# A decoder block on eight cores: query scale from a bound, input transposed by token halves, the step's floor on GpSimd, single tiles on the whole array, and a new order of work

## What was changed

- The scale of M no longer comes from the norm of the product M, but from a bound, the product of the norm of Wk and that of Wq with its bias; their squares are taken by ScalarE as the weights land, and two sums over the partitions go to banks of their own.
- The transposed input lies in PSUM by halves of the tokens and no longer by halves of the channels; taking it, its low half and the query products go half by half. The first sequence's high halves are both taken by ScalarE.
- In the last stage `step` is max(amax, floor)/7 with floor = least x sqrt(var + eps) from GpSimd, and `qinv` is its reciprocal; rstd cancels, and enters again in `qs`.
- Single tiles run the context product against the contexts of two sequences or a doubled one (128 columns), and their gated product sums over 128 rows, scaled by a half.
- Unit 0's result is written by VectorE as that of the others; the ScalarE copy and the GpSimd addition are gone.
- The queues of all engines are in a new order.

```diff
 def unit_rstd(k, u):                       # GpSimd
-    ins = tensor_tensor(rstd[k][u], var[k][u], mhalf, ALU.pow)
+    ins = tensor_tensor(rstd[k][u], var[k][u], mhalf, ALU.pow)   # var times by = least^2 for k == 2
+    if k == 2:
+        link(ins)
+        ins = tensor_tensor(floor[u], var[k][u], rstd[k][u], ALU.mult)
...
-def add_residual(u):
-    nc.gpsimd.tensor_tensor(yout..., yrow..., x3..., ALU.add)
...
-def bias_norm(): ...                       # ScalarE
-def m_norms():
-    for kc in range(KC):
-        act.wait_ge(m_psum, kc + 1)
-        activation(wv_sq[:, kc, :], M_PART[kc], ACT.Square, accum_out=redm[:, kc:kc + 1])
+def weights_norms():
+    activation(bias_sq[:], bq_sb, ACT.Square, accum_out=sqb[:, 0:1])
+    act.wait_ge(ld_wk, 16)
+    activation(tern_p[:], wk_sb[:], ACT.Square, accum_out=sqk[:, 0:1])
+    act.wait_ge(ld_wq, 16)
+    activation(wf_abs[:], wq_sb[:], ACT.Square, accum_out=sqq[:, 0:1])
...
 def m_scales():                            # VectorE
-    dve.wait_ge(m_total, 1)
+    dve.wait_ge(k_total, 1)
+    link(tensor_scalar(norm_k[:], K_TOTAL, W_MIN, None, ALU.max))
+    dve.wait_ge(q_total, 1)
+    link(tensor_scalar(norm_m[:], Q_TOTAL, W_MIN, norm_k[:, 0:1], ALU.max, ALU.mult))
...
-def input_hi(b, halves):
-    for kc in halves: ... xT_hi[b][:, kc, :] <- bank(b, kc)[:]
+def input_hi(b, h):
+    cols = slice(h * H, (h + 1) * H)       # H = 256 tokens
+    ... xT_hi[b][:, :, cols] <- bank(b, h)[:].rearrange("p (k t) -> p k t", k=KC)
...
 def gated(u):
-    tensor_tensor(gated_h[u][:], place_b(u)[0:n * F, 0:P], gel[u][:], ALU.mult)
+    scalar_tensor_tensor(gated_h[u][:], place_b(u)[:, 0:P], n / 2, gel[u][:], ALU.mult, ALU.mult)
...
 def quant_scale(u):
-    link(*[tensor_scalar(step, amax, rstd, QUANT_MIN * ROOT_C, ALU.mult, ALU.max) for j in range(n)])
-    link(reciprocal(inv[u][:], step[u][:]))
-    for j in range(n):
-        ins = tensor_scalar(qinv, inv, rstd, ACT_MAX, ALU.mult, ALU.mult)
+    link(*[tensor_scalar(step, amax, floor, 1.0 / ACT_MAX, ALU.max, ALU.mult) for j in range(n)])
+    reciprocal(qinv[u][:], step[u][:])
 def output_step(u):
-    qs = step * qc
+    qs = step * rstd * qc
...
 # ScalarE queue
-m_norms() bias_norm() m_high() value_weights_norm() input_hi(0, (0,)) value_weights_hi()
+weights_norms() m_high() input_hi(0, 0) value_weights_norm() input_hi(0, 1) value_weights_hi()
-... rounding(1) ffn_taken(0) sums_taken(4) ...
+... rounding(1) sums_taken(4) rounding(2) ...
 # VectorE queue
-m_low() input_hi(0, (1,)) input_lo(0, 0) input_lo(0, 1) wv_scales() input_var(1, 0) ...
+input_lo(0, 0) m_low(0) wv_scales() m_low(1) input_lo(0, 1) input_var(1, 0) ...
-quant_scale(0) cross_attended(3) gated(4) crossed_stats(3) quant_scale(1) cross_attended(4)
+cross_attended(3) gated(4) crossed_stats(3) quant_scale(0) cross_attended(4)
 # TensorE queue, start
-combined_weights() query_bias() keep_warm(1) m_sum() keep_warm(4)
+combined_weights(0) weights_sums() combined_weights(1) query_bias()
 # TensorE queue, second sequence
-scores(0, 2) input_transposes(1, all) scores(0, 3) prob_transposes(0, 0) prob_transposes(0, 1)
-query(1) attend(0, 0) ... attend(0, 1) value(1, 0) value(1, 1) scores(1, 0)
+scores(0, 2) input_transposes(1, 0..3) scores(0, 3) value(1, 0) prob_transposes(0, 0)
+prob_transposes(0, 1) query(1, ...) ... value(1, 1) prob_transposes(0, 3) attend(0, 0) attend(0, 1) scores(1, 0)
 # TensorE queue, tail
-gated_context(1) normalised_transposes(3) sums_transposes(0) gated_context(2) context_scores(3)
-hadamard(0) normalised_transposes(4) sums_transposes(1) gated_context(3) context_scores(4)
-hadamard(1) sums_transposes(2) gated_context(4) quant_transposes(0) sums_transposes(3) hadamard(2)
+gated_context(1) normalised_transposes(4) context_scores(3) gated_context(2) sums_transposes(0)
+context_scores(4) gated_context(3) hadamard(0) sums_transposes(1) gated_context(4)
+sums_transposes(2) sums_transposes(3) hadamard(1) hadamard(2) quant_transposes(0)
```

More of the change, by code:

```diff
@@ L34 @@
 V_DOWN = 2.0 ** -8
+W_DOWN = 2.0 ** -4
+W_MIN = 2.0 ** -62
 NORM_MIN = 2.0 ** -100
@@ L51, in build @@
     NH = NT // 2
+    H = 2 * P
     NU = len(UNITS)
@@ L128, in build @@
         bias_sq = sb("bias_sq", [P, KC], F32)
-        redw = sb("redw", [P, 1], F32)
-        least = sb("least", [P, 1], F32)
-        redm = sb("redm", [P, KC], F32)
+        sqb, sqk, sqq = (sb(n, [P, 1], F32) for n in ("sqb", "sqk", "sqq"))
+        norm_k = sb("norm_k", [P, 1], F32)
+        norm_m = sb("norm_m", [P, 1], F32)
         sqv = sb("sqv", [P, 1], F32)
@@ L209, in build @@
         m_psum, w_psum, wf_psum = sem("m_psum"), sem("w_psum"), sem("wf_psum")
-        m_norm, w_norm, m_total = sem("m_norm"), sem("w_norm"), sem("m_total")
+        b_norm, k_norm, q_norm, k_total, q_total = (sem(n) for n in ("b_norm", "k_norm", "q_norm", "k_total", "q_total"))
         wv_norm, wv_total = sem("wv_norm"), sem("wv_total")
@@ L223, in build @@
         xn0_ready = [[sem(f"xn0_ready_{b}_{i}") for i in range(NT)] for b in range(B)]
-        xT_psum, xT_ready = sem("xT_psum"), sem("xT_ready")
-        xT_hi_ready = [[sem(f"xT_hi_ready_{b}_{kc}") for kc in range(KC)] for b in range(B)]
-        q_psum, q_hi_ready, q_ready = sem("q_psum"), sem("q_hi_ready"), sem("q_ready")
+        xT_psum = sem("xT_psum")
+        xT_ready = [[sem(f"xT_ready_{b}_{h}") for h in range(NH)] for b in range(B)]
+        xT_hi_ready = [[sem(f"xT_hi_ready_{b}_{h}") for h in range(NH)] for b in range(B)]
+        q_psum = [[sem(f"q_psum_{b}_{mc}") for mc in range(KC)] for b in range(B)]
+        q_hi_ready, q_ready = sem("q_hi_ready"), sem("q_ready")
         v_psum, v_hi_ready, v_ready = sem("v_psum"), sem("v_hi_ready"), sem("v_ready")
@@ L399, in _ @@
             halves(1)
-            unit_rstd(2, 1)
             halves(2)
             halves(3)
+            unit_rstd(2, 1)
+            halves(4)
             unit_rstd(2, 2)
             unit_rstd(2, 3)
-            halves(4)
             unit_rstd(2, 4)
-            add_residual(0)
         @block.scalar
         def _(act):
-            def input_hi(b, halves):
[L412 to L421, removed]
-            def m_norms():
-                for kc in range(KC):
-                    act.wait_ge(m_psum, kc + 1)
-                    nc.scalar.activation(wv_sq[:, kc, :], M_PART[kc], ACT.Square, scale=V_DOWN,
-                                         accum_out=redm[:, kc:kc + 1]).then_inc(m_norm, 1)
+            def input_hi(b, h):
+                cols = slice(h * H, (h + 1) * H)
+                act.wait_ge(xT_psum, NH * b + h + 1)
+                nc.scalar.activation(xT_hi[b][:, :, cols], bank(b, h)[:].rearrange("p (k t) -> p k t", k=KC), ACT.Copy, scale=XN_UP)\
+                    .then_inc(xT_hi_ready[b][h], 1)
+            def weights_norms():
+                act.wait_ge(ld_early, 16)
+                nc.scalar.activation(bias_sq[:], bq_sb, ACT.Square, scale=W_DOWN, accum_out=sqb[:, 0:1])\
+                    .then_inc(b_norm, 1)
+                act.wait_ge(ld_wk, 16)
+                nc.scalar.activation(tern_p[:], wk_sb[:], ACT.Square, scale=W_DOWN, accum_out=sqk[:, 0:1])\
+                    .then_inc(k_norm, 1)
+                act.wait_ge(ld_wq, 16)
+                nc.scalar.activation(wf_abs[:], wq_sb[:], ACT.Square, scale=W_DOWN, accum_out=sqq[:, 0:1])\
+                    .then_inc(q_norm, 1)
             def m_high():
@@ L532, in quantised_taken @@
                                      bias=unrnd[:, 0:1]).then_inc(qT_ready, 1)
[L534 to L540, removed]
             act.dma_start(early_sb[:], early).then_inc(ld_early, 16)
-            m_norms()
-            bias_norm()
+            weights_norms()
             m_high()
+            input_hi(0, 0)
             value_weights_norm()
-            input_hi(0, (0,))
+            input_hi(0, 1)
             value_weights_hi()
@@ L706, in query_scales, with m_low @@
                 nc.vector.tensor_scalar(exp_scale[:], pw[0][:], S_EXP, None, ALU.mult)
[L708 to L712, removed]
+            def m_low(kc):
+                dve.wait_ge(m_hi_ready, kc + 1)
+                nc.vector.scalar_tensor_tensor(m_lo[:, kc, :], M_PART[kc], wsc[0][:, 0:1], m_hi[:, kc, :],
+                                               ALU.mult, ALU.subtract).then_inc(m_ready, 1)
             def wv_scales():
                 dve.wait_ge(wv_total, 1)
-                link(nc.vector.tensor_scalar(norm_v[:], TOTAL[1], NORM_MIN, None, ALU.max))
+                link(nc.vector.tensor_scalar(norm_v[:], V_TOTAL, NORM_MIN, None, ALU.max))
                 link(nc.vector.tensor_scalar(pw[1][:].bitcast(I32), norm_v[:].bitcast(I32), 1, EXPONENT,
@@ L729, in ternary_scale, with ternary_step @@
                     .then_inc(wsb_ready, 1)
-            def ternary_steps():
+            def ternary_step(j):
                 dve.wait_ge(wsb_ready, 1)
[L734 to L738, removed]
```

(121 more changed lines are left out.)

216 lines of the change are left out of this document (108 added, 108 removed).

## The program it belongs to

```python
x = x + attn(layernorm(x))      # x: 16 x 512 x 256
x = x + xattn(layernorm(x), ctx, ctx, ctx)
x = x + ffn(layernorm(x), weight)

def attn(x):                    # one head, width 256
    q, k, v = x @ Wq.T + bq, x @ Wk.T + bk, x @ Wv.T + bv
    return softmax(causal(q @ k.T / 16)) @ v
def xattn(x, w1, v1, w2):       # per sequence: ctx, 64 x 256
    h = x @ w1.T                # w1 = v1 = w2 = ctx
    return (gelu(h) * h) @ w2
def ffn(x, w):
    xh = x @ H                  # Hadamard, 256 x 256
    s = clip(max|xh| per row, 1e-5) / 7
    xq = clip(round(xh / s), -8, 7) * s
    ws = clip(mean|w| per row, 1e-5)
    return xq @ (ternary(w / ws) * ws).T
```

## Baseline

| | |
|---|---|
| Median of 3 runs | 69.73 us (69.21 to 69.99) |
| Profiled execution | 69.44 us, span 67.4 us on the slowest core |
| Spans of the 8 cores | 66.1 to 67.4 us |
| Busy: PE / DVE / ACT / POOL | 88% / 76% / 65% / 47% |
| Chain that ended last | PE 53%, DVE 28%, DMA 8%, ACT 4% |
| PE busy in 18 to 24, 24 to 30, 30 to 36, 36 to 42 us | 5.85, 5.18, 6.00, 5.66 of 6 us |
| DVE busy in 10 to 14, 14 to 18 us | 3.55, 3.86 of 4 us |
| DVE busy in 50 to 54, 54 to 58, 58 to 62 us | 3.58, 3.83, 3.69 of 4 us |
| Granted TensorE clock | 1.00 in every stage of this core |
| Longest waits of PE after the start | 0.8 us for DVE pT_lo, 0.7 us in two for ACT qT |

### Its profile

The page is one execution under the profiler, slowest core; times in us unless marked ns, Lnnn a source line. Parts: engine busy times, 40 slices in busy tenths (PEclk is TensorE's granted clock), DMA queues, the critical chain, the costliest instruction groups (busy, mean ns, idle before and its releaser), DMA issues.

```text
span 67.4 us, 1322 instructions; the slowest of 8 cores (66.1 to 67.4 us)
## 1 busy us (share of the span) xinstructions
PE 59.6 (88%) x432; PEld 42.2 (63%) x433; DVE 51.3 (76%) x162; ACT 43.5 (65%) x99; POOL 31.9 (47%) x55
## 2 busy tenths in 40 slices
PE   3996999999999995999999997999999999986820
PEld 1331895743877752679957995684769779774600
DVE  1000737999999999999857789989799899999640
ACT  3400245608987983979866988996853677999400
POOL 3000070003999964001999505545998798570000
PEclk9999999999999999999999999999999999999999
DMA  0895159882000000000000000000000000004453
GB/s 0 224 247 157 47 204 267 218 272 77 0 0 10 0 0 0 5 0 5 0 0 10 0 0 0 0 0 0 5 0 0 0 10 0 0 0 156 156 193 118
DMA packets 2470, 4.01 MB, mean 59 GB/s; under 512 B 288, under 2 KB 800, under 8 KB 2464
## 3 DMA queue, kind: packets, MB, share of 16 engines
q1 hardware_dynamic: 2320, 3.87, 19.1%
q10 hardware_dynamic: 144, 0.07, 0.3%
HBM read 2.88 MB, written 1.05 MB: 58 GB/s over the span
## 4 chain that ended last, share of the span: by engine, by line
PE 53%; DVE 28%; DMA 8%; ACT 4%; issue 2%; SPq 1%; DVEq 0%
PE bank L960 36%; DMA wq_sb<-in_wq 8%; PE bank L1132 5%; DVE st L632 4%; PE bank L1121 3%; DVE tern_n L737 2%; PE bank L1110 2%; PE bank L1140 2%; DVE negmax L781 2%; DVE q_lo L770 2%; DVE xn L651 2%; DVE pT_lo L787 2%; DVE x L805 2%; DVE xT_lo L765 2%; ACT qT L531 2%
## 5 line engine op out<-in xcount | busy, mean ns | idle before, releaser
L632 DVE BATCH_NORM_STATS2 st<-x 128x6 f32<-128x512 f32 x10 | 7.0, 698 | 6.1 <-DMA x<-in_x 6.1
L317 POOL TENSOR_TENSOR rstd<-var,mhalf 128x2 f32<-128x2 f32 x4 | 3.2, 810 | 13.8 <-DVE var L645 13.8
L967 PE MATMUL bank<-warm 128*128 128x512 bf16 x20 | 7.8, 517 | 1.2 <-DVE warm L636 1.2
L339 POOL TENSOR_TENSOR rstd<-var,mhalf 128x2 f32<-128x2 f32 (+1 forms) x10 | 6.5, 651 | 0.8
L960 PE MATMUL bank<-v_hi,pT_hi 128*128 128x256 f16 x20 | 5.5, 274 | 1.0 <-DVE pT_lo L787 0.8
L355 POOL TENSOR_TENSOR sums<-x 128x256 f32<-128x256 f32 (+1 forms) x10 | 6.0, 621 | 0.4 <-DVE x L817 0.4
L347 POOL TENSOR_TENSOR xv<-x,late_sb 128x512 f32<-128x512 f32 x4 | 5.5, 1390 | 0.0
L960 PE MATMUL bank<-v_hi,pT_lo 128*128 128x256 f16 x20 | 5.5, 273 | 0.0
L960 PE MATMUL bank<-v_lo,pT_hi 128*128 128x256 f16 x20 | 5.4, 272 | 0.0
L960 PE MATMUL bank<-late_sb,uT 128*128 128x128 f32 x32 | 4.7, 284 | 0.4 <-ACT uT L517 0.4
L967 PEld LDWEIGHTS bank<-warm 128*128 128x128 bf16 x21 | 2.6, 130 | 3.9 <-issue 2.5
(11 more groups left out here) (135 smaller groups left out, 171.8 us busy)
## 6 DMA issues: line engine op xcount, KB each, us to landing
x<-in_x SPq DMA_DIRECT2D x4, 256.0 KB, 5.6
out_y<-yout SPq DMA_DIRECT2D x3, 256.0 KB, 2.1
late_sb<-in_late SPq DMA_DIRECT2D x1, 320.0 KB, 6.5
wk_sb<-in_wk SPq DMA_DIRECT2D x1, 256.0 KB, 3.1
wq_sb<-in_wq SPq DMA_DIRECT2D x1, 256.0 KB, 5.3
wvT_sb<-in_wvT SPq DMA_DIRECT2D x1, 256.0 KB, 3.2
wfT_sb<-in_wffnT SPq DMA_DIRECT2D x1, 256.0 KB, 6.8
ctx_sb<-in_ctx_kv SPq DMA_DIRECT2D x2, 128.0 KB, 5.9
```

Of the source, the lines that this page charges most:

```text
L339: nc.gpsimd.tensor_tensor(rstd[k][u][:], var[k][u][:], mhalf[:, 0:UNITS[u][2]], ALU.pow)\
L632: return nc.vector.bn_stats(dst.rearrange("p i s -> p (i s)"), src[:, first:first + 2, :].rearrange("p i c -> p c i"))
L967: mm(WF_BANK[:], warm[:, 0:P], warm[:], start=True, stop=True)
```

## On the chip

Faster: a run takes 3.2% less time than it did.

The kernel went from 69.53 us (median of 4 runs, 69.21 to 69.99) to 67.41 us (median of 4 runs, 66.72 to 68.02). The ratio is 0.968, with a 95% interval of 0.962 to 0.975. The median and the range count every run; the ratio leaves out two runs of the changed kernel in which one die was slower than the other.

A forecast was written before the change was run, and what follows sets the result against it. It took TensorE as busy 88% of the span and VectorE 76%, with the chain of waits changing between them. It summed 69.7 - 1.8 - 0.5 = 67.4 us, with queue slippage 67.6 us, range 66.2 to 69.4 us.

The forecast's parts named there:

- the start: VectorE's chain from the scale to the first scores: first scores were to come about 1.8 us earlier.
- The scale comes 1.2 us earlier: At the start, squaring the query weights from their landing puts the scale near 9.6 us instead of 10.76.
- One transposed half leaves VectorE, 0.65 us: In VectorE's chain at the start, one transposed half fewer was to take 0.65 us off.
- The middle counts 0: Between start and tail, TensorE is nearly full with unchanged work; the early start passes through, with 0 further gain.
- a loss from the new order: In the middle, the new order might lose as much as it takes from TensorE's 0.8 us wait.
- The tail, 0.5 us: In the last stages, less ScalarE and VectorE work; later maxima and rounding limit the gain at the end to 0.5 us.
- Single tiles on the whole array: In the tail, running single tiles on the whole array was counted as no gain.

## Review

### Why the prediction was right on the time and wrong in its terms

The prediction said 67.6 us and the kernel takes 67.41 us, but all four of its terms were off, and they cancelled: that the time agrees so closely is luck. It took the gain of 2.3 us as 1.8 us from the start and 0.5 us from the tail; on the slowest core the start lost 0.8 us, and the middle and the tail gained 2.5 us.

**Main cause.** The time fell because the last stages, from the first gate to the last output row, take 19.13 us instead of 20.44 (-1.31 us on every undisturbed core), and the middle, from first scores to that gate, 23.85 us instead of 25.01 (-1.16 us). The start gave nothing to the slowest core, which has the first scores at 20.23 us against 19.46 before. For the last stages the cause is shown: with the old arithmetic put back into the changed kernel they took 21.13 us, and the kernel 68.08 us. Of these 2.00 us, 1.14 are unit 0's copy through ScalarE (put back alone: 20.27 us) and 0.85 the multiplication of the step and its inverse with rstd (put back alone: 19.98 us). The new order of the queues gains 0.59 us only with this arithmetic; with the old one it costs 0.69 us. For the middle the cause is shown in part only, as said below.

**"The scale comes 1.2 us earlier" - the step that failed, in part.** It was read on the one core whose query weights landed last (6.47 us). There the scale ended at 10.76 us, but on the fastest core before it ended at 9.17 us. After, cores at full clock have it at 9.43 to 10.02 us: the scale is now bound by the input's statistics on VectorE, as the prediction saw. It ends 1.63 to 1.65 us after VectorE begins the statistics of the second half of the input, on all eight cores; before, it was 1.30 to 3.10 us, and 2.70 us on the slowest. So for the core that it was read on the prediction was nearly right (8.06 us and 1.65 us make 9.71 us, an estimate, against its 9.6 us), while cores whose weights are multiplied early gain nothing. What it left out is that another core is then the slowest, the one whose input lands last: its statistics began at 8.61 us and its scale ended at 10.24 us, 0.52 us earlier than before and not 1.2. With the scale taken again from the product and the five idle matmuls of before, against the bound with three, the slowest core's scale came 1.0 us later and the median core's 0.3 us; the kernel took 67.62 us instead of 67.13, which is within the scatter of both.

**"One transposed half leaves VectorE, 0.65 us" - mis-sized.** From scale to first scores all changes together brought 0.24 us (8.70 to 8.46); no run has this one alone. The operation went, but VectorE then waited for ScalarE to do it, as core 0 of the changed kernel shows:

```profile
10.88 0.14 DVE L702 TENSOR_SCALAR exp_scale<-pw_m 128x1 f32<-128x1 f32 x1
...
11.52 0.69 DVE L759 SCALAR_TENSOR_TENSOR xT_lo<-bank,xT_hi 128x512 f16<-128x512 f32 x1 [0.50 <-ACT xT_hi L415]
```

**Not foreseen at all: the half clock.** The change drops the idle matmuls ahead of the first transposes. On the slowest core TensorE then runs one-column products and stands idle for 0.86 us, and its clock falls to 0.50 (the windows from 11 to 13 us); scale to scores took 9.99 us there instead of 8.46. As the metric is the slowest core, that cost 1.5 us, and up to the first scores the slowest core came out 0.77 us later than before (20.23 against 19.46 us). The gap is not enough for a fall: three other cores had 0.92 to 0.99 us of it at full clock. Three idle matmuls put back took the fall away on all eight cores of the profiled execution (8.45 to 8.54 us), and no core fell at that place in five further edits that had them; but the time was 0.968 of the kernel before with them and without. The Trainium skill, "TensorE: Matmul & The Clock Gate", section "Part 1: The HAM clock gate", says that the clock gate has two settings, 2.4 GHz and half of it, and that how busy the engine has been sets which; the granted clock of 1.00 and 0.50 in these windows agrees. Why cores with the same gap differ stays open.

**"The middle counts 0" - failed.** It gained 1.16 us: 16.80 to 15.92 us up to the last maximum, 8.20 to 7.93 us from there to the gate. The trace of before had named the loss, 0.8 us of TensorE behind the probability halves, with VectorE in two ternary comparisons of 1.12 and 1.76 us just ahead. The change splits them and moves them behind three maxima, where GpSimd has finished its additions; there they take 0.68 us each, 1.5 us less in sum, and TensorE's longest wait for these halves is 0.2 us. Put together again ahead of the third maximum, with the readout of the ternary scale in front of them, they made the same stretch 18.32 us at full clock. This shows that the new order on TensorE doesn't make the gain alone. It doesn't show how much the comparisons make, since VectorE also waited 0.95 us longer for TensorE at that readout. The 0.27 us between last maximum and gate stay unexplained. The prediction set the wait off against a loss from the new order that didn't come.

**"The tail, 0.5 us" - right way, mis-sized.** It gained 1.31 us. The prices of the removed pieces were right (0.84 us of ScalarE, 0.33 us a pair on VectorE). What was underrated is where they stood: both in rigid queues, each with the chain behind it. The copy waited 0.31 us for TensorE with the next rounding queued after it, and 0.31 and 0.84 us are its 1.14. Single tiles on the whole array counted as nothing, and copy and step together explain 1.99 of the 2.00 us, which leaves nothing for them.

**What stays open.** With the clock held up, the longest computing core ended 1.95 us earlier (61.28 instead of 63.23 us), but the time was 67.13 us against 67.41, on chips where the kernel before took 69.05 and 69.53. The last stores landed 2.56 to 4.11 us after the last row instead of 2.36 to 2.87. All five stores are issued within 3.0 us in the changed kernel, where before they took 5.0 us. That alone doesn't make them slow, as the 2.36 to 2.87 us are of that kernel. With the idle matmuls the cores are also closer to each other; whether that makes the stores slower wasn't tried.

### What to carry to other kernels

Cut a trace at a few marks and compare the stages core by core before judging a change: here stages repeat within 0.03 us while the time scatters over 1.3 us, and a term read on the slowest core may hold for that core alone. When an operation moves in a queue, compare its duration too, and what the other engines do beside it: two comparisons took 2.88 us beside GpSimd's additions and 1.36 us behind them. In queues fixed by hand, ask of each operation whose input comes late what stands behind it: a copy of 0.84 us cost 1.14, and the same new order was a gain of 0.59 us or a loss of 0.69 depending on the arithmetic in it. When a change makes idle matmuls ahead of a wait look spare, look at the granted clock on every core, and at the whole time too: here they held the clock and didn't shorten the kernel.

### What the runs showed of the hardware that was not expected

- An idle gap of 0.86 us after one-column products came with the half clock on core 3 of the changed kernel, and one of 1.22 us on core 4, while cores 1, 5 and 6 kept 1.00 through gaps of 0.92 to 0.99 us. In the kernel with the comparisons early, seven cores had a gap of 2.2 us and one of 2.5 us; six of the eight fell to 0.50 within 1.4 us of its end, while cores 0 and 5 stayed at 1.00. So one gap in one kernel may or may not cost the clock, and the cores that fell there took 1.5 to 1.8 us longer (19.84 to 20.14 us against 18.32).
- A VectorE comparison of two 128x512 f32 tensors took 0.68 us on all cores with GpSimd at rest, but 1.10 to 1.20 and 1.76 us in the kernel before and 1.56 to 1.82 us in the one with the comparisons early, where it started during GpSimd's additions of 128x512 f32. Most of these additions took 1.27 us, the last one of before, beside both comparisons, 1.72 to 1.74 us. Other VectorE operations that ran beside the additions, such as the value's low half with 0.68 us, were not longer.
- The stretch from the last output row to the end, which holds only the landing of the last stores, ranges from 2.4 to 4.1 us between cores and kernels of equal output size; in one pair of kernels it came with nearly all of a gain in the computation lost.
